# Row sums on VectorE, larger transfers in the Hadamard stage, and a deferred epilogue in a transformer layer

## The edit

`emit_stats` takes the row sum with a reduction on VectorE instead of an accumulating pass on ScalarE; VectorE waits for the tile's load itself. B2's 64 loads and 64 stores of a pass become 8 and 8, each of eight row blocks. In B3 there are two accumulators, the products go round three PSUM tiles instead of four (the fourth holds the epilogue's scaled tile), the scale row is bfloat16 and loaded by GpSimd's queue, and a quarter's epilogue is emitted behind the third group of the next quarter; the last one stays at the end. Some tiles move to other places in SBUF.

```diff
         def emit_stats(src_tile_fn, sink_fn, sp, extra_dv_wait=None):
-            AC.emit(lambda ac: ac.activation(sink_fn(), src_tile_fn(), AF.Identity,
-                                             accum_out=statc[:, sp:sp + 1]))
+            if extra_dv_wait is not None:
+                for w_ in extra_dv_wait:
+                    DV.wait(*w_)
+            DV.emit(lambda dv: dv.reduce_sum(statc[:, sp:sp + 1], src_tile_fn(), axis=AX.X))
+            DV.wait(DV, DV.n)
+            DV.emit(lambda dv: dv.tensor_scalar_mul(statc[:, sp + 1:sp + 2],
+                                                    statc[:, sp:sp + 1], -1.0 / D))
             AC.wait(AC, AC.n)
             mss = AC.emit(lambda ac: ac.activation(sink_fn(), src_tile_fn(), AF.Square,
                                                    accum_out=statc[:, sp + 2:sp + 3]))
             DV.wait(AC, mss)
...
@@ B2
-            for c in range(JC):
-                SYVQ[p].emit(lambda sy, e=e, c=c, p=p: sy.dma_start(
-                    out=vq2[p][:, c * 256:(c + 1) * 256],
-                    in_=v_dram[c * 128:(c + 1) * 128, e * 256:(e + 1) * 256]))
+            for cg in range(8):
+                def ldq(sy, e=e, cg=cg, p=p):
+                    src_ap = v_dram[cg * 1024:(cg + 1) * 1024, e * 256:(e + 1) * 256]
+                    src_ap = src_ap.rearrange("(c q) t -> q c t", q=128)
+                    dst_ap = vq2[p][:, cg * 8 * 256:(cg + 1) * 8 * 256].rearrange(
+                        "q (c t) -> q c t", t=256)
+                    return sy.dma_start(out=dst_ap, in_=src_ap)
+                SYVQ[p].emit(ldq)
...
+            for cg in range(8):
+                def stq(sy, e=e, cg=cg, p=p):
...
+                SYV2[p].emit(stq)
@@ B3
-        acc = stB3.enter_context(nc.sbuf_tensor("acc", [128, TC * 512], F32))
+        accs = [stB3.enter_context(nc.sbuf_tensor(f"acc{i}", [128, TC * 512], F32))
+                for i in range(2)]
...
+        pep = pd[3]
...
+        def emit_epilogue(ihq):
+            ap = ihq % 2
+            for tch in range(TC):
+                b = tch % 2
+                if SYY[b].n > 0:
+                    SY.wait(SYY[b], SYY[b].n)
+                if len(m_yst) >= 2:
+                    SY.wait(DV, m_ep_dv[ihq * TC + tch - 2])
+                mxl = SYE[b].emit(lambda sy, tch=tch, ihq=ihq, b=b: sy.dma_start(
+                    out=ep[b][:, :],
+                    in_=x2_dram[tch * 128:(tch + 1) * 128, ihq * 512:(ihq + 1) * 512]))
+                DV.wait(SYE[b], mxl)
+                DV.wait(DV, DV.n)
+                DV.emit(lambda dv, tch=tch, ihq=ihq, ap=ap: dv.tensor_mul(
+                    pep[:, :], accs[ap][:, tch * 512:(tch + 1) * 512],
+                    wsdp_b[:, ihq * 512:(ihq + 1) * 512]))
+                DV.wait(DV, DV.n)
+                mepd = DV.emit(lambda dv, b=b: dv.tensor_add(
+                    ep[b][:, :], ep[b][:, :], pep[:, :]))
+                m_ep_dv.append(mepd)
+                SY.wait(DV, mepd)
+                myst = SYY[b].emit(lambda sy, tch=tch, ihq=ihq, b=b: sy.dma_start(
+                    out=yout[tch * 128:(tch + 1) * 128, ihq * 512:(ihq + 1) * 512],
+                    in_=ep[b][:, :]))
...
         for ihq in range(4):
-            m_accz = DV.emit(lambda dv: dv.memset(acc[:, :], 0.0))
+            ap = ihq % 2
+            m_accz = DV.emit(lambda dv, ap=ap: dv.memset(accs[ap][:, :], 0.0))
             for sg in range(8):
...
-                    par = tch % 4
+                    par = tch % 3
...
-            for tch in range(TC):
...
+                if sg == 2 and ihq > 0:
+                    emit_epilogue(ihq - 1)
+        emit_epilogue(3)
```

More of the change, by code:

```diff
@@ L190, in build_nc @@
         G2h = sb("G2h", [128, 1024], F32)
-        Hh = [sb(f"H{i}", [128, D], BF16) for i in range(2)]
-        zbf = sb("zbf", [128, D], BF16)
-        hb = sb("hb", [128, D], F32)
         onesb = sb("onesb", [1, 128], BF16)
@@ L216, in emit_stats @@
             DV.wait(AC, mss)
[L217 to L220, removed]
             DV.emit(lambda dv: dv.tensor_scalar_mul(statc[:, sp + 3:sp + 4],
@@ L390, in build_nc @@
                 AC.wait(DV, m_prep_ac[jp - 2])
+            edw = [(SYG[b], m_ld)]
+            if jp == 0:
+                edw.append((DV, m_coefs))
             mvar, mrs = emit_stats(lambda b=b: G[b][:, :], lambda: zbf[:, :], sp,
-                                   extra_dv_wait=(DV, m_coefs) if jp == 0 else None)
+                                   extra_dv_wait=edw)
             DV.wait(AC, mrs)
@@ L439, in build_nc @@
         bet_b = stA.enter_context(nc.sbuf_tensor("bet_b", [128, D], BF16))
+        zbf = stA.enter_context(nc.sbuf_tensor("zbf", [128, D], BF16))
+        hb = stA.enter_context(nc.sbuf_tensor("hb", [128, D], F32))
+        Hh = [stA.enter_context(nc.sbuf_tensor(f"H{i}", [128, D], BF16)) for i in range(2)]
         for c in range(DC):
@@ L682, in build_nc @@
         uT_s = stB1.enter_context(nc.sbuf_tensor("uT_s", [128, DC * T], BF16))
+        HhB = [stB1.enter_context(nc.sbuf_tensor(f"HB{i}", [128, D], BF16)) for i in range(2)]
         su_b = stB1.enter_context(nc.sbuf_tensor("su_b", [128, D], F32))
@@ L729, in build_nc @@
                 AC.wait(DV, m_b0_norm[j - 2])
-            mvar, mrs = emit_stats(lambda b=b: G[b][:, :], lambda: zbf[:, :], sp)
+            mvar, mrs = emit_stats(lambda b=b: G[b][:, :], lambda: vchB[0][:, :], sp,
+                                   extra_dv_wait=[(SYG[b], mld)])
             DV.wait(AC, mrs)
@@ L742, in build_nc @@
                 DV.emit(lambda dv, b=b, hx=hx: dv.tensor_mul(
-                    Hh[b][:, hx * 1024:(hx + 1) * 1024], G2h[:, :],
+                    HhB[b][:, hx * 1024:(hx + 1) * 1024], G2h[:, :],
                     su_b[:, hx * 1024:(hx + 1) * 1024]))
@@ L752, in bfly @@
                 def bfly(dv, b=b, dist=dist, blkw=blkw, ngrp=ngrp, which=0):
-                    vv = Hh[b][:, :].rearrange("p (g two q) -> p g two q", two=2, q=blkw)
+                    vv = HhB[b][:, :].rearrange("p (g two q) -> p g two q", two=2, q=blkw)
                     a = vv[:, :, 0, :]
@@ L779, in build_nc @@
                     ptB[slot][:, 0:128],
-                    Hh[b][:, c * 128:(c + 1) * 128], i128b_s[:, :]))
+                    HhB[b][:, c * 128:(c + 1) * 128], i128b_s[:, :]))
                 AC.wait(PE, mt)
@@ L955, in build_nc @@
             SY.wait(DV, prev)
[L956 to L959, removed]
+            for cg in range(8):
+                def stq(sy, e=e, cg=cg, p=p):
+                    dst_ap = v2_dram[cg * 1024:(cg + 1) * 1024, e * 256:(e + 1) * 256]
+                    dst_ap = dst_ap.rearrange("(c q) t -> q c t", q=128)
+                    src_ap = vq2[p][:, cg * 8 * 256:(cg + 1) * 8 * 256].rearrange(
+                        "q (c t) -> q c t", t=256)
+                    return sy.dma_start(out=dst_ap, in_=src_ap)
+                SYV2[p].emit(stq)
             m_v2st[e] = SYV2[p].n
@@ L973, in build_nc @@
         ep = [stB3.enter_context(nc.sbuf_tensor(f"ep{i}", [128, 512], F32)) for i in range(2)]
-        epw = stB3.enter_context(nc.sbuf_tensor("epw", [128, 512], F32))
-        wsdp_b = stB3.enter_context(nc.sbuf_tensor("wsdp_b", [128, D], F32))
+        wsdp_b = stB3.enter_context(nc.sbuf_tensor("wsdp_b", [128, D], BF16))
         pd = [stB3.enter_context(nc.psum_tensor(f"pd{i}", [128, 512], F32)) for i in range(4)]
-        SYR.emit(lambda sy: sy.dma_start(out=wsdp_b[0:1, :], in_=wsdpin[:, :]))
-        m_wsl = SYR.n
-        PE.wait(SYR, m_wsl)
+        pep = pd[3]
+        GP.wait(PE, m_b2_end_pe)
+        GP.wait(DV, m_b2_end_dv)
+        GP.wait(SYV2[0], m_b2_end_sy[0])
+        GP.wait(SYV2[1], m_b2_end_sy[1])
+        GPB.emit(lambda gp: gp.dma_start(out=wsdp_b[0:1, :], in_=wsdpin[:, :]))
+        m_wsl = GPB.n
+        PE.wait(GPB, m_wsl)
         PE.wait(SYV2[0], m_b2_end_sy[0])
@@ L984, in build_nc @@
             mmm = PE.emit(lambda pe, s=s: pe.matmul(
-                pd[0][:, :], onesr[0:1, :], wsdp_b[0:1, s * 512:(s + 1) * 512],
+                pd[0][:, :], onesb[0:1, :], wsdp_b[0:1, s * 512:(s + 1) * 512],
                 start=True, stop=True))
@@ L995, in build_nc @@
         m_sg_pe = {}
+        m_acc_ep = {}
         DV.wait(SYV2[0], m_b2_end_sy[0])
@@ L998, in build_nc @@
         first = True
+        def emit_epilogue(ihq):
[22 more added lines that the diff above has]
+                    in_=ep[b][:, :]))
+                m_yst.append(myst)
+            m_acc_ep[ap] = DV.n
+        m_ep_dv = []
         for ihq in range(4):
-            m_accz = DV.emit(lambda dv: dv.memset(acc[:, :], 0.0))
+            ap = ihq % 2
+            m_accz = DV.emit(lambda dv, ap=ap: dv.memset(accs[ap][:, :], 0.0))
+            m_last_add = {}
             for sg in range(8):
@@ L1043, in build_nc @@
                     DV.wait(PE, mdm)
-                    madd = DV.emit(lambda dv, tch=tch, par=par: dv.tensor_add(
-                        acc[:, tch * 512:(tch + 1) * 512],
```

(10 more changed lines are left out.)

## The computation

```python
z = einsum('btd,ed->bte', layernorm(x), W)
m = gated_scan(sigmoid(lam_logit), z)            # four decays
h = z + einsum('btdk,k->btd', m, eta)
x = x + (gamma * (h - mu) * rsqrt(var + 1e-5) + beta)
u = fwht(layernorm(x) * SU_ug) / 64              # Walsh-Hadamard over 2048
v = silu(u @ W_gate.T * (Ws_gate * 64)) * (u @ W_up.T * (Ws_up * 64))
v = fwht(v * SU_dp) / 64                         # Walsh-Hadamard over 8192
y = x + v @ W_down.T * (Wscale_dp * 64)
```

## The kernel as it stood

| what | us |
|---|---|
| time, median of 2 runs (lowest, highest) | 7356.81 (7291.18, 7422.43) |
| the profiled execution's time, and its span | 7267.31, 7265.8 |
| 730 to 1671 us: most of the prefix pass, own tiles normed | 941 |
| 1671 to 2288 us: A1 | 617 |
| 2288 to 2640 us: the tiles of B0 | 352 |
| 2744 to 4514 us: B1 (TensorE busy throughout, granted clock 1.00) | 1770 |
| 4514 to 5860 us: B2 (TensorE busy 182, VectorE 538, granted clock 0.50) | 1346 |
| 5860 to 7266 us: B3 (TensorE busy 899, VectorE 470, granted clock 0.82) | 1406 |
| clearing `acc` (L1000), one of four | 6.885 |

### Its profile

One profiled execution on the slowest core, in us unless ns is written; L12 is line 12 of the kernel. 1 busy time (PEld: TensorE's weight loads), 2 busy tenths in 40 slices (PEclk: granted clock), 3 DMA queues, 4 the chain that ended last, 5 costly groups with the idle time before them and its releaser, 6 DMA issues.

```text
span 7265.8 us, 52569 instructions; the slowest of 8 cores (7222.0 to 7265.8 us)
## 1 busy us (share of the span) xinstructions
PE 3502.3 (48%) x16547; PEld 1521.0 (21%) x16547; DVE 2117.1 (29%) x2735; ACT 1238.8 (17%) x2315; POOL 161.1 (2%) x310
## 2 busy tenths in 40 slices
PE   0000000126664129999999998111111166667584
PEld 0000000012221004444444443000000022223231
DVE  0101333343344431111111111333444433333332
ACT  0012666542112331000000000111111100000000
POOL 1000000000000000000000000000000011010010
PEclk9999999956665559999999999555555578888787
DMA  9999444321111111121121111211111165556463
GB/s 111 115 129 165 143 151 152 112 76 47 58 58 52 46 48 38 58 61 56 53 64 58 53 59 51 55 46 46 46 46 46 46 168 123 156 129 173 114 175 99
DMA packets 428230, 633.20 MB, mean 87 GB/s; under 512 B 48506, under 2 KB 343998, under 8 KB 403390
## 3 DMA queue, kind: packets, MB, share of 16 engines
q1 hardware_dynamic: 386176, 520.76, 22.8%
q0 software_dynamic: 41792, 109.08, 12.2%
HBM read 638.05 MB, written 167.77 MB: 111 GB/s over the span
## 4 chain that ended last, share of the span: by engine, by line
PE 42%; DVE 17%; ACT 10%; DMA 10%; another core or an unknown queue 7%; SPq 7%; issue 5%; DVEq 0%; ACTq 0%; POOL 0%; POOLq 0%
PE pd L1036 12%; PE pu L852 12%; PE pg L859 12%; DMA ep<-x_dram 4%; DMA G<-xfull 3%; SPq L957 3%; SPq L913 3%; DVE vq L945 3%; DVE btmp L943 3%; ACT zbf L211 2%; ACT zbf L214 2%; PE pz L589 2%; DVE vq L947 2%; ACT vq L927 1%
## 5 line engine op out<-in xcount | busy, mean ns | idle before, releaser
L1036 PE MATMUL pd<-wdsl,v2sl 128*128 128x512 bf16 x4096 | 892.9, 381 | 401.2 <-DMA v2sl<-v_dram 385.0
L852 PE MATMUL pu<-uT_s,wslab 128*128 128x512 bf16 x4096 | 907.4, 380 | 0.8 <-ACT uT_s L801 0.8
L859 PE MATMUL pg<-uT_s,gslab 128*128 128x512 bf16 x4096 | 904.9, 379 | 0.0
L923 PE MATMUL pq<-vq,h_s 128*128 128x256 bf16 x512 | 179.3, 372 | 1060.1 <-DMA vq<-v_dram 966.0
L874 DVE SCALAR_TENSOR_TENSOR vtmp<-pu,wsupT,silb 128x1024 f32<-128x1024 f32 x128 | 164.3, 1284 | 1551.2 <-ACT silb L868 1551.2
L1036 PEld LDWEIGHTS pd<-wdsl,v2sl 128*128 128x128 bf16 x4096 | 402.4, 98 | 892.8 <-issue 415.1
L420 PE MATMUL pp<-w4b,H 128*128 128x4 bf16 x1792 | 63.5, 166 | 1028.4 <-DVE H L412 1028.4
L1044 DVE TENSOR_TENSOR acc<-acc,pd 128x512 f32<-128x512 f32 x512 | 352.1, 688 | 579.1 <-PE pd L1036 579.1
L852 PEld LDWEIGHTS pu<-uT_s,wslab 128*128 128x128 bf16 x4096 | 401.1, 98 | 486.5 <-issue 4.6
L859 PEld LDWEIGHTS pg<-uT_s,gslab 128*128 128x128 bf16 x4096 | 401.0, 98 | 483.0
L943 DVE TENSOR_TENSOR btmp<-vq 128x8192 bf16<-128x8192 bf16 x48 | 212.4, 4425 | 759.8 <-ACT vq L927 755.6
(11 more groups left out here) (136 smaller groups left out, 2115.3 us busy)
## 6 DMA issues: line engine op xcount, KB each, us to landing
v2sl<-v_dram SPq DMA_DIRECT2D x256, 512.0 KB, 12.4
G<-xfull SPq DMA_DIRECT2D x112, 1024.0 KB, 4.9
wup_bf<-wupT POOLq DMA_DIRECT2D x16, 2048.0 KB, 162.2
wgate_bf<-wgateT POOLq DMA_DIRECT2D x16, 2048.0 KB, 477.3
G<-xown SPq DMA_DIRECT2D x32, 1024.0 KB, 5.8
wslab<-wup_bf SPq DMA_DIRECT2D x512, 64.0 KB, 2.1
gslab<-wgate_bf SPq DMA_DIRECT2D x512, 64.0 KB, 2.0
v_dram<-vchB SPq DMA_DIRECT2D x64, 512.0 KB, 2.8
```

Of the source, the lines that this page charges most:

```text
L852: last = pe.matmul(pu[par][:, s * 512:(s + 1) * 512], wslab[w % 2][:, c * 256 + jj * 128: c * 256 + (jj + 1) * 128], uT_s[:, c * T + hh * ...
L859: last = pe.matmul(pg[par][:, s * 512:(s + 1) * 512], gslab[w % 2][:, c * 256 + jj * 128: c * 256 + (jj + 1) * 128], uT_s[:, c * T + hh * ...
L923: mmq = PE.emit(lambda pe, c=c, par=par, p=p: pe.matmul(pq[par][:, 0:256], h128_s[:, :], vq2[p][:, c * 256:(c + 1) * 256], start=True, sto ...
L1036: last = pe.matmul(pd[par][:, :], v2sl[sp_][:, jj * T + tch * 128: jj * T + (tch + 1) * 128], wdsl[sp_][:, jj * 512:(jj + 1) * 512], start ...
```

## A guess before measuring

No single engine bounds the kernel; four stages have different limits. 150 + 34 + 10 - 24 = 170 us off the profiled 7267 gives 7097; with timed runs a little above the profiled one, 7110 us was predicted, range 6990 to 7225.

## Timing with the edit

New time over old: 0.970, so faster.

The changed kernel takes 7057.7 us (median of 11 runs) against 7323.1 us (median of 10 runs of the kernel before in the same sessions). The ratio is 0.970, with a 95% interval from 0.967 to 0.973: faster by 3%.

What follows compares the result with a forecast made beforehand.

Steps and rivals of the forecast that it cites:

- Large transfers: Hadamard stage over 8192 inner columns: eight 512 KB transfers instead of 64 save 19 us in each of eight passes, about 150 us.
- the 41 us: Hadamard stage over 8192 columns: assumed time of a pass's stores and loads after the change, between 28 and 60 us.
- Row sums before the Hadamard of 2048 columns: Stage before that Hadamard: the first pass over the tile moves to idle VectorE; 16 tiles save 2.1 us each, 34 us.
- Row sums in the prefix pass: Prefix pass: VectorE's chain becomes as long as ScalarE's was, saving about 10 us.
- Row sums in the recurrence: Recurrence: the reduction queues behind the carry, so nothing is gained.
- Down projection: Down projection: the gap between quarters moves and stays; clearing the other accumulator, 6.9 us at three boundaries, loses about 24 us.
- The sum of 170 us: Whole kernel: 150 + 34 + 10 - 24 = 170 us off the profiled 7267, so 7097.
- The rival: Hadamard stage: 512-byte rows move no faster in large transfers, nothing gained, about 7260 us; within 2% was given 0.34.

## Review

### Why the prediction was right, and where its sum was off

The time of 7057.7 us lies in the range of 6990 to 7225 and the direction was right. The main cause is the one named: the Hadamard stage over the 8192 columns was held by the issue of 128 small transfers a pass, and 16 large ones free it. With the large transfers put into the kernel before and nothing else, it took 7026.6 us beside 7248.5 us, as fast as the whole change (7027.5 at its fastest). The stage fell from 1364.2 to 1142.4 us on core 0.

Term by term, on core 0:

- **Large transfers: 150 us forecast, 222 measured.** The mechanism was right and the size off. The mis-sized term is the 41 us that I took for a pass's stores and loads, a cautious middle between 28 us (the issue time of 60.45 us times the DMA engines' busy share of 0.46) and 60. From the first store's issue to the first matmul 34.9 us were measured, against 62.7 before, and 27.7 us were saved a pass instead of 19. The DMA engines went from 0.46 busy at 137 GB/s to 0.97 at 249. The lower bound was not quite reached. It came from a stretch that was mostly stores; over a whole pass's stores and loads, a busy share of 1 would have meant 283 GB/s before (133 / 0.47) and 261 after (240 / 0.92), so the same bytes cost the engines 8% more busy time when they come without pauses.
- **How large is large enough.** With transfers of 128 KB in place of 512 KB, 201.6 of the 221.8 us stayed, and a pass took 2 us longer. The Trainium skill, "DMA: Bandwidth & Descriptors", section "Measured (HBM→SBUF, 128 partitions, SWDGE, issued from GpSimd)", has the rule to batch transfers to 1 MiB or more for three quarters of peak. No run here used 1 MiB; here, with many transfers queued, nine tenths of the gain came at an eighth of that size.
- **Row sums before the Hadamard of 2048 columns: 34 us forecast, 31 measured.** VectorE was idle while the copies of the tile before ran, and took the row sum there.
- **Row sums in the prefix pass: 10 us forecast, 28 measured, 31 with the own tiles.** I expected VectorE's chain to become about as long as ScalarE's had been. Over the last 90 tiles on core 0 it was 6.75 us a tile against 6.97, which is 20 us, and the tiles before them ended 8 us earlier.
- **Row sums in the recurrence: nothing forecast, 3 us lost.** The row sum waits in VectorE's program until the carry is cast, as forecast; no run shows where the 3 us come from.
- **Down projection: 24 us lost by forecast, 53 measured on core 0.** That the deferred epilogue hides nothing held: the wait behind the next quarter's third group, where the epilogue now stands, is 119 to 123 us where the one between quarters was 121 to 131. Its cause was half of the story. I named SyncE's queue and a wait for VectorE; with the epilogue's loads and stores taken off SyncE's queue the gap only fell from 123 to 108 us, since the fourth group's additions stand behind the epilogue in VectorE's program. Clearing the other accumulator cost 28.4 us in three waits (24 forecast), and 7.2 us more because TensorE's granted clock was 0.50 when the next group began. Missed was another term: with three product tiles for sixteen products, a group's last product and the next group's first fall on the same tile, which costs 1.05 us at a group's start, 26.3 us in 25 waits. With four tiles again these waits are gone and the stage is 33 to 36 us shorter. With the whole stage as before, the kernel takes 6971.5 us at its fastest, beside 7027.5.

So misses of opposite sign partly cancelled: 72 us too little in the Hadamard stage and about 20 in the prefix pass, against 29 us of loss not foreseen in the down projection. The sum of 170 us was 228 on core 0; that 7110 came as near to 7057.7 as it did owes something to luck. The rival, that the 512-byte rows move no faster when queued in large transfers, fell: the engines moved 249 GB/s where they had moved 137.

### What to carry to other kernels

When the DMA engines are about half busy in a stretch in which a queue only issues, the issue is the likely limit, and issue time times busy share gives a floor for what larger transfers can reach (here 28 us, with 34.9 measured). A deferred block of work is not hidden while it stands in the in-order program of an engine that the next work needs: follow the loads' queue and the engine that frees the buffers, both. Look also at why the block is long: here each tile's load was issued only behind the store of the tile before, about 5 us of waiting for 1.4 us of work, and no run moved those loads ahead. And when a ring of buffers gets shorter, check the count of uses against it where one loop ends and the next begins.

### What the runs showed that was not expected

The issue of a large transfer is not constant: eight stores of 512 KB held SyncE for 11.4 us and eight loads 17.8 us, 1.4 and 2.2 us each, against 0.47 us for one of 64 KB and 0.52 us for one of 128 KB. The sum, 29.2 us, is a little less than the 33.7 us that the bytes take, as if the queue were held back by the transfers. The first pass bears this out in part: its eight loads, with none of these stores ahead of them, held SyncE for 11.1 to 14.1 us on the eight cores, against 16.9 to 18.6 us for the next eight loads, which stand behind eight stores. The rest is not separated from a cost of issuing more rows.

TensorE's granted clock was 1.00 (2.4 GHz) in the group before a clearing and 0.50 (1.2 GHz) in the first 2.4 us behind it, with a wait of 9.48 us between them (core 0). With the slower start each of these three waits cost 11 to 12 us.
